# A DLRM tower: the products inside pairs of fields in quarters of the array, with six kernel slots

### Which function is being tuned?

```python
e = jnp.stack([tbl_0[ids[:, 0]], ..., tbl_31[ids[:, 31]]], axis=1)
rows, cols = np.triu_indices(32, k=1)
p, q = e[:, rows, :], e[:, cols, :]
pij = jnp.einsum('bpe,dpe,bpd->bp', p, kernel, q)
z = pij @ W.T + b
h = jnp.concatenate([z, dense_ctx], axis=1)
h = jnp.maximum(h @ W_top1 + b_top1, 0.0)
h = jnp.maximum(h @ W_top2 + b_top2, 0.0)
y = h @ W_top3
```

### What was edited?

The inner steps become four full ones, each for two neighbouring quads, and two lone ones a piece in place of four. A lone step covers eight pairs: for each four of them, four 64 x 64 products in the four quarters of the array, of which each reads one half (even or odd field) of one pair. VectorE multiplies all 128 partitions with `lone_sb`, into which four DMAs a piece put the other field of each pair. A piece has 62 steps, 31 groups and 31 loads. The inner groups stand at other places in the order, one batch of each piece has three groups, GpSimd folds from group 97 of 124 (98 of 128 before), which is 24 folds for 27, and there are six kernel slots for eight.

```diff
-INNER_STEPS = []
-for _half in (QUAD_ORDER[0:4], QUAD_ORDER[4:8]):
-    for _two in (_half[1::-1], _half[3:1:-1]):
-        INNER_STEPS += [[(kind, 2 * q, 2 * q + 1) for q in _two] for kind in ("full", "lone")]
+INNER_STEPS = [[("full", 2 * q, 2 * q + 1) for q in QUAD_ORDER[_at + 1:_at - 1 if _at else None:-1]]
+               for _at in range(0, QUADS, 2)]
+INNER_STEPS += [[("lone", j) for j in js] for js in ((2, 3), (0, 1))]
...
-GROUP_ORDER = _quads[:1] + _inners[:1] + _quads[1:6] + _inners[1:2] + _quads[6:26] + _inners[2:] + _quads[26:]
+GROUP_ORDER = _quads[:6] + _inners[:1] + _quads[6:26] + _inners[1:] + _quads[26:]
...
-KERNEL_SLOTS = 8
+KERNEL_SLOTS = 6
...
-POOL_FOLDS_FROM = 98
+POOL_FOLDS_FROM = 97
...
-BATCHES = [(piece, (g, g + 1)) for piece in range(PIECES) for g in range(0, GROUPS, 2)]
+BATCH_STARTS = (0, 2, 4, 6, 9, 11, 13, 15, 17, 19, 21, 23, 25, 27, 29, GROUPS)
+BATCHES = [(piece, tuple(range(g, end))) for piece in range(PIECES) for g, end in zip(BATCH_STARTS, BATCH_STARTS[1:])]
...
+            def move_lone(k):
+                piece = TAKES[k][0]
+                if piece > 0:
+                    sp.wait_ge(product_ready, LAST_LONE_STEP + 1 + len(PIECE_STEPS) * (piece - 1))
+                sp.wait_ge(take_copied, k + 1)
+                for r in range(2):
+                    for c in range(2):
+                        sp.dma_start(lone_sb[EMB * c:EMB * (c + 1), :, r, :],
+                                     pairs_sb[EMB * (1 - r):EMB * (2 - r), piece % 2, 2 * r + c::4, :]
+                                     ).then_inc(lone_moved, 16)
...
-                    made = inner_products(piece, g, i, 0, 2)
-                    nc.vector.tensor_tensor(made[EMB:P], inner[EMB:P, :, 0, :],
-                                            pairs_sb[EMB:P, home, m:last_m + 1:last_m - m, :], ALU.mult)
-                    nc.vector.tensor_tensor(made[0:EMB], inner[0:EMB, :, 1, :],
-                                            pairs_sb[0:EMB, home, n:last_n + 1:last_n - n, :], ALU.mult
+                    _, j = units[0]
+                    dve.wait_ge(lone_moved, 16 * 4 * (piece + 1))
+                    made = inner_products(piece, g, i, 0, 4).rearrange("p (u c) w -> p u c w", c=2)
+                    nc.vector.tensor_tensor(made, inner[:, :, :, :], lone_sb[:, j:j + 2, :, :], ALU.mult
                                             ).then_inc(product_ready, 1)
...
+                    if kind == "lone":
+                        for r, c in ((0, 0), (1, 0), (0, 1), (1, 1)):
+                            rows = slice(EMB * r, EMB * (r + 1))
+                            last = matmul(bank_pair(FILL_OF_STEP[k])[EMB * c:EMB * (c + 1), r, columns],
+                                          kernels[rows, load % KERNEL_SLOTS, at + EMB * c:at + EMB * (c + 1)],
+                                          pairs_sb[rows, piece % 2, 4 * m + 2 * r + c, :], start=True, stop=True,
+                                          tile_position=(EMB * r, EMB * c))
+                        continue
```

More of the change, by code:

```diff
@@ L64 @@
 STEPS = [(piece, *step) for piece in range(PIECES) for step in PIECE_STEPS]
+LAST_LONE_STEP = max(k for k, step in enumerate(PIECE_STEPS) if step[2][0][0] == "lone")
 GROUP_END = {(step[0], step[1]): k for k, step in enumerate(STEPS)}
@@ L71 @@
 INNER_ROW = 4 * (QUAD_GROUPS - (ROW_TILES - 1) * POSITIONS)
-INNER_TILES = [(k, i) for k, units in enumerate(INNER_STEPS) for i in range(4 if units[0][0] == "full" else 2)]
+INNER_TILES = [(k, i) for k, units in enumerate(INNER_STEPS) for i in range(4)]
 INNER_SERIAL = {tile: d for d, tile in enumerate(INNER_TILES)}
@@ L113 @@
 LAGS = {None: 3, "dve": 4, "pool": 6}
-BATCHES = [(piece, (g, g + 1)) for piece in range(PIECES) for g in range(0, GROUPS, 2)]
+BATCH_STARTS = (0, 2, 4, 6, 9, 11, 13, 15, 17, 19, 21, 23, 25, 27, 29, GROUPS)
+BATCHES = [(piece, tuple(range(g, end))) for piece in range(PIECES) for g, end in zip(BATCH_STARTS, BATCH_STARTS[1:])]
+BATCH_OF_GROUP = {(piece, g): b for b, (piece, groups) in enumerate(BATCHES) for g in groups}
 BATCH_END = [GROUP_END[piece, groups[-1]] for piece, groups in BATCHES]
@@ L132, in batch_that_frees @@
     old = GROUPS * piece + g - GROUP_BUFFERS
-    return old // 2 if old >= 0 else None
+    return BATCH_OF_GROUP[old // GROUPS, old % GROUPS] if old >= 0 else None
 def last_group_of_tile(piece, tile):
@@ L141, in last_group_of_tile @@
         g = GROUP_ORDER.index(("quads", POSITIONS * (tile + 1) - 1))
-    return GROUPS // 2 * piece + g // 2
+    return BATCH_OF_GROUP[piece, g]
 def step_pairs(k):
     pairs = set()
-    for kind, a, b in STEPS[k][3]:
-        pairs |= {a, 2 * b, 2 * b + 1} if kind == "quad" else {a, b}
+    for kind, *of in STEPS[k][3]:
+        if kind == "quad":
+            pairs |= {of[0], 2 * of[1], 2 * of[1] + 1}
+        else:
+            pairs |= set(of) if kind == "full" else set(range(4 * of[0], 4 * of[0] + 4))
     return pairs
@@ L211 @@
 for _k, (_piece, _pairs) in enumerate(TAKES):
-    if _piece > 0:
+    if _piece > 0 or _pairs[0] == 0:
         _load = next(load for load in range(KERNEL_SLOTS, LOADS)
@@ L265, in dlrm_tower @@
         quads_sb = sb("quads_sb", [P, 2, QUADS, 2, WIDTH])
+        lone_sb = sb("lone_sb", [P, FPAIRS // 4, 2, WIDTH])
         kernels = sb("kernels", [P, KERNEL_SLOTS, LOAD_COLS])
@@ L322, in dlrm_tower @@
         lookup_tables_loaded = sem("lookup_tables_loaded")
+        lone_moved = sem("lone_moved")
         one_hot_made = sem("one_hot_made")
@@ L441, in move_quads @@
                                      ).then_inc(quads_moved[pairs[0] // 2 // QUADS_A_TAKE], 16)
+            def move_lone(k):
[8 more added lines that the diff above has]
+                                     ).then_inc(lone_moved, 16)
             for load in range(KERNEL_SLOTS, LOADS):
                 for k in QUADS_BEFORE_LOAD.get(load, []):
-                    move_quads(k)
+                    if TAKES[k][0] > 0:
+                        move_quads(k)
+                    if TAKES[k][1][0] == 0:
+                        move_lone(k)
                 sp.wait_ge(filled, FILL_OF_STEP[last_step_of_load(load - KERNEL_SLOTS)] + 1)
@@ L603, in _ @@
                 inner = bank_pair(FILL_OF_STEP[k]).rearrange("p c (u w) -> p u c w", w=WIDTH)
-                kind, m, n = units[0]
-                _, last_m, last_n = units[-1]
+                kind = units[0][0]
                 if i == 0 and batch_that_frees(piece, g) is not None:
@@ L610, in _ @@
                 if kind == "quad":
+                    _, m, n = units[0]
                     if piece == 0 and n == QUADS - 1:
@@ L621, in _ @@
                 elif kind == "full":
+                    _, _, n = units[0]
+                    _, _, last_n = units[-1]
                     second = pairs_sb[:, home, n:last_n + 1:last_n - n, :].unsqueeze(2)
@@ L743, in reduce_inners @@
                 for step in range(GROUP_STEPS * k, GROUP_STEPS * (k + 1)):
-                    for i in range(4 if INNER_STEPS[step][0][0] == "full" else 2):
+                    for i in range(4):
                         d = INNER_SERIAL[step, i]
@@ L826, in _ @@
                 for i in range(2):
-                    kind, m, n = units[i % len(units)]
+                    kind, m, *_ = units[i % len(units)]
                     at = STEP_COLS * (k % STEPS_A_LOAD) + P * i
+                    columns = slice(WIDTH * i, WIDTH * (i + 1))
+                    if kind == "lone":
[6 more added lines that the diff above has]
+                        continue
                     for chunk in range(2):
                         rows = slice(EMB * chunk, EMB * (chunk + 1))
-                        moving_pair = n if kind == "lone" and chunk == 1 else m
-                        last = matmul(bank_pair(FILL_OF_STEP[k])[:, chunk, WIDTH * i:WIDTH * (i + 1)],
+                        last = matmul(bank_pair(FILL_OF_STEP[k])[:, chunk, columns],
                                       kernels[rows, load % KERNEL_SLOTS, at:at + P],
-                                      pairs_sb[rows, piece % 2, moving_pair, :], start=True, stop=True,
+                                      pairs_sb[rows, piece % 2, m, :], start=True, stop=True,
                                       tile_position=(EMB * chunk, 0))
@@ L880, in lay_out @@
         step = GROUP_STEPS * k + i
-        for u, (kind, m, n) in enumerate(units):
+        for u, (kind, *of) in enumerate(units):
+            m, n = of if kind != "lone" else (of[0], None)
             if kind == "quad":
@@ L897, in lay_out @@
             else:
[L898 to L901, removed]
+                for r in range(2):
+                    for c in range(2):
+                        pair = 4 * m + 2 * r + c
+                        moving, second = 2 * pair + r, 2 * pair + 1 - r
+                        stream[at, r, :, u, EMB * c:EMB * (c + 1)] = weights(moving, second)
```

(1 more changed line is left out.)

### What did one profiled run look like?

The page is one execution under the profiler, slowest core; times in us unless marked ns, Lnnn a source line. Parts: engine busy times, 40 slices in busy tenths (PEclk is TensorE's granted clock), DMA queues, the critical chain, the costliest instruction groups (busy, mean ns, idle before and its releaser), DMA issues.

```text
span 440.7 us, 9477 instructions
## 1 busy us (share of the span) xinstructions
PE 422.5 (96%) x4038; PEld 282.5 (64%) x4038; DVE 324.8 (74%) x319; ACT 38.3 (9%) x67; POOL 308.3 (70%) x283
## 2 busy tenths in 40 slices
PE   0989999999999899999999999999999999999997
PEld 0456677676777676776767667676777777654442
DVE  0517877778789889898897989999899989970000
ACT  1121011010000000000100010101000100001213
POOL 4777777777777777777777777777789999940000
PEclk9979999999999999999999999999999999999999
DMA  6253664344455454644553556454554353000000
GB/s 175 80 137 100 192 161 116 100 123 123 114 142 168 137 146 123 168 123 129 160 166 108 155 137 165 123 165 124 148 167 120 114 149 101 21 1 1 1 0 0
DMA packets 37255, 51.64 MB, mean 117 GB/s; under 512 B 8584, under 2 KB 16002, under 8 KB 37214
## 3 DMA queue, kind: packets, MB, share of 16 engines
q1 hardware_dynamic: 28356, 41.93, 31.6%
q0 software_dynamic: 8064, 8.27, 9.8%
q10 hardware_dynamic: 794, 0.84, 0.7%
HBM read 44.46 MB, written 0.00 MB: 101 GB/s over the span
## 4 chain that ended last, share of the span: by engine, by line
PE 89%; DVE 5%; issue 2%; DMA 2%; SPq 1%; ACT 1%; DVEq 0%; ACTq 0%
PE banks L833 50%; PE row_sums L735 19%; PE banks L783 6%; PE banks L709 4%; PE banks L794 3%; PE row_sums L750 3%; PE banks L683 2%; DVE products L618 2%; DMA quads_sb<-in_w_rows 2%; PE banks L694 1%; DVE products L630 1%; PE banks L718 1%; DVE products L624 1%; DVE products L579 1%; SPq L438 1%
## 5 line engine op out<-in xcount | busy, mean ns | idle before, releaser
L472 POOL DMA_INDIRECT gathered<-in_tbl,ids_sb x252 | 245.1, 973 | 81.5 <-issue 72.3
L618 DVE TENSOR_TENSOR products<-banks,quads_sb 128x1024 f32<-128x1024 f32 x224 | 260.1, 1216 | 47.0 <-PE banks L833 33.9
L833 PE MATMUL banks<-pairs_sb,kernels 64*128 64x256 f32 x2048 | 247.4, 388 | 2.6 <-ACT pairs_sb L496 1.4
L833 PEld LDWEIGHTS banks<-pairs_sb,kernels 64*128 64x128 f32 x2048 | 191.1, 188 | 56.4 <-issue 27.3
L735 PE MATMUL row_sums<-products,quad_selector 128*32 128x256 f32 x1456 | 91.0, 383 | 0.0
L479 POOL TENSOR_TENSOR products<-products 128x1024 f32<-128x1024 f32 x27 | 63.0, 2366 | 7.4 <-DVE products L618 7.2
L735 PEld LDWEIGHTS row_sums<-products,quad_selector 128*32 128x32 f32 x1456 | 41.1, 109 | 39.3 <-DVE products L618 10.6
L496 ACT ACTIVATE pairs_sb<-banks 128x256 f32<-128x256 f32 (+1 forms) x28 | 18.4, 659 | 181.6 <-PE banks L709 156.3
L783 PE MATMUL banks<-sums,w_head 128*128 128x512 f32 x64 | 27.9, 594 | 0.0
L643 DVE COPY quads_sb<-banks 1x128 f32<-1x128 f32 x2 | 0.6, 288 | 29.4 <-PE banks L806 29.4
L709 PE MATMUL banks<-identity_sb,gathered 128*128 128x128 f32 x126 | 20.0, 287 | 2.2 <-DVE products L618 1.1
(11 more groups left out here) (36 smaller groups left out, 75.5 us busy)
## 6 DMA issues: line engine op xcount, KB each, us to landing
kernels<-in_kernel_stream SPq DMA_DIRECT2D x128, 256.0 KB
quads_sb<-pairs_sb SPq DMA_DIRECT2D x96, 64.0 KB
gathered<-in_tbl,ids_sb POOLq DMA_INDIRECT x252, 2.9
quads_sb<-in_w_top SPq DMA_DIRECT2D x1, 512.0 KB, 6.8
quads_sb<-in_w_rows SPq DMA_DIRECT2D x1, 512.0 KB, 8.6
w_top_sb<-in_w_top SPq DMA_DIRECT2D x1, 512.0 KB
products<-in_tbl ACTq DMA_DIRECT2D x2, 250.0 KB
quads_sb<-pairs_sb SPq DMA_DIRECT2D x8, 32.0 KB
```

Source lines behind the costliest of these rows:

```text
L472: nc.gpsimd.indirect_dma_start(gathered[:, cell // 2, t, cell % 2, EMB * odd:EMB * (odd + 1)], None, tables[field], bass.IndirectOffsetOnA ...
L618: nc.vector.tensor_tensor(quad_products(piece, g)[:, :, i, :, :], inner[:, :, :, :], second.to_broadcast([P, 2, 2, WIDTH]), ALU.mult).then ...
L833: last = matmul(bank_pair(FILL_OF_STEP[k])[:, chunk, WIDTH * i:WIDTH * (i + 1)], kernels[rows, load % KERNEL_SLOTS, at:at + P], pairs_sb[r ...
```

### How fast was the old version?

| | before |
|---|---|
| median of 3 runs | 442.14 us (442.12 to 442.55) |
| the profiled execution: its time, its span | 442.76 us, 440.7 us |
| busy: TensorE, VectorE, GpSimd, ScalarE | 422.5, 324.8, 308.3, 38.3 us |
| granted TensorE clock, mean | 0.991 |
| steps' matmuls (L833), sums (L735, L750), head (L783) busy | 247.4, 105.3, 27.9 us |
| gathers on GpSimd (L472) | 252, 245.1 us busy |
| kernel loads | 128 of 256 KB |
| DMA | 51.64 MB, mean 117 GB/s |

### What did the forecast say?

The prediction took TensorE's busy time as the limit in pieces 1 and 2. Steps, sums, VectorE's products and gathers summed as 442.1 - 7.3 + 1.4 - 1 + 0.5 = 435.7 us, range 432.5 to 440.

### Did it help?

| | before | after |
|---|---|---|
| median | 442.13 us (4 runs, 441.27 to 442.55) | 436.87 us (4 runs, 436.44 to 438.52) |
| profiled execution: time, span | 442.76, 440.7 us | 436.44, 434.6 us |
| TensorE busy | 422.5 us | 412.5 us |
| VectorE busy | 324.8 us | 312.5 us |
| GpSimd busy | 308.3 us | 302.4 us |

What follows compares the result with a forecast made beforehand.

Steps and rivals of the forecast that it cites:

- TensorE's steps and sums: TensorE over the whole kernel: eight steps dropped return 7.3 us, sums of three groups no longer folded cost +1.4 us.
- TensorE is the limit.: Pieces 1 and 2, 120 to 220 us: TensorE busy 98.58 of 100 us, VectorE 88.63, so TensorE's time counts.
- A lone step costs what an old one costs: New lone steps: four quarters run in parallel, sixteen matmuls cost about 0.93 us, so eight dropped steps return 7.3 us.
- Gathers keep their pace; +0.5 us: GpSimd's gathers: take at 316.65 moves to about 310.5, its last gather issued near 306; +0.5 us booked.
- The smaller terms: Beside the steps: +1.4 us for sums, about -1 us for VectorE's half-height products, +0.5 us for gathers; loads should fit.
- The sums: Three groups fewer folded on GpSimd, eight sums instructions each on TensorE, 24 x 58 ns = +1.4 us.
- VectorE's half-height products: Early in piece 0: products like one of 0.69 us hold TensorE up; losing them gives about -1 us.
- The rival for slower: Six slots: loads behind twelve moves late, TensorE waits some 3 us in each of four pieces, serialized quarters; about 448 us; slower 0.09.
- The twelve transfers: Moves ahead of kernel loads: twelve take 7.7 us to issue, eight 5.13; a load's lead is 13.8 us, should fit.

### Why was the prediction right, and where two of its steps were not?

The forecast was 435.7 us, 6.4 us faster; measured were 436.87 us, 5.3 us faster. The direction and the size hold, but two terms of the sum were too small, what the gathers cost by about 2 us and what VectorE gives by about 1.3, and these two errors partly cancelled; so the total is in part luck.

**The main cause.** The changed kernel is faster mainly because TensorE has eight steps fewer, and it is only 5.3 us faster because GpSimd's stream of gathers holds it. Both are shown by a run. With every lone matmul of the changed kernel issued twice, which gives TensorE back the time of eight steps (some 7.6 us), it took 440.97 us, 4.1 more (3.6 among runs with a mean clock of 1.0). With four gathers (5.0 us of GpSimd) taken out of the changed kernel it took 431.69 us, 5.2 less. The kernel before had already lost 2.2 us to the gathers: without the same four it took 439.7 us in place of 441.89. So without them the change is worth 8.0 us (439.7 to 431.69), and with them 5.3. The two kernels begin the sums of GpSimd's first folds at 331.6 and 332.2 us, both behind a last gather that ends at 327 us in either; only behind that point does the changed one run shorter, 102.4 us in place of 109.1, with 44 steps left for 50. Four of these six steps were moved ahead of that point, since the folds start later in the last piece.

The 8.0 us divide as follows. In the kernel before without the four gathers, one VectorE product a lone step in place of two of half height took the time from 439.7 to 437.38 us: about 2.3 us are VectorE's relief. The other 5.7 us, from 437.38 to 431.69, are TensorE's steps and sums, which the forecast put at 7.3 - 1.4 = 5.9; TensorE's busy time differs by as much between the traces of these two kernels (419.0 and 413.1 us). With the gathers in, 2.7 us of the 8.0 are lost. These are differences of medians, some of them between runs made at different times, and each can be off by about 1 us.

**"TensorE is the limit."** True of the stretch from 120 to 220 us of the trace, too simple for the kernel. There TensorE was busy 98.58 of 100 us and waited for no gather; but a table of waits tells who waits, not how near the next engine is. In the kernel before, two folds were ready at about 331.8 us for sums that began at 331.6. With the four gathers taken out of the kernel before, it took 439.7 us in place of 441.89, so GpSimd already held TensorE in part of its executions.

**"A lone step costs what an old one costs"**, argued from the look-up and the sums, which share the array by columns, and put at 0.93 us: right. It takes 0.945 us; two lone steps take 1.89 us where two ordinary ones take 1.93, so eight steps fewer are worth about the 7.3 us forecast. The steps' busy time fell by 7.7 us between the two profiled executions, but two early steps of the old one ran at the lower clock, 2.08 and 2.10 us in place of 1.06; against a trace of the old steps at the full clock (245.6 us) it fell by 5.9.

**"Gathers keep their pace; +0.5 us"**: this is the step that failed. The stream did keep its pace, 1.25 us a gather, but TensorE had moved ahead and waited 1.66 us at 37, 2.92 at 204 and 1.47 us for folds at 332, 6.1 us in the trace and 5.2 by the run without four gathers. As the kernel before already lost 2.2 us to the gathers, the change lost some 3 us more by these two runs (2.7 by the difference of 8.0 and 5.3), where 0.5 was booked. The forecast priced one take only, that of 316.65 us, which at 309.51 indeed waited for nothing. The other takes and the first folds were left out, though all of them hang on the same stream.

**The smaller terms** erred in the other direction. The sums were put at +1.4 us for three groups that are no longer folded; their busy time rose by 0.6, and that of the sums of the inner products, left out of the forecast, fell by 2.3 us (about 1.1 from start to start). VectorE's half-height products were put at 1 us in the first piece alone. With the four gathers out of the way, replacing them by one product in the kernel before was worth about 2.3 us over all pieces; in the traces, TensorE's waits for VectorE fell from 2.7 us before to 0.3 after. TensorE's busy time fell by 10.0 us between the two profiled executions, but only by 6.2 against the trace of the kernel before at the full clock (418.7 us, with four gathers less and the same matmuls), close to the 5.9 of the terms.

**The rival for slower**, loads that come late with six slots behind twelve moves: did not come. After the change TensorE's matmuls wait for no kernel load and its weight loads once, for 0.4 us; with the lone matmuls issued twice the matmuls waited 0.3 us for one. The twelve transfers take 5.2 + 3.5 us to issue, a microsecond more than the 7.7 forecast, and fit. The sum of that rival was off too: 12 us of waits and the 7.3 us on top of 435.7 make 455 us, not 448.

Two things stay open: how much of the time the new order of the inner groups gives or costs by itself, and how much the later start of the folds gives. Neither was tried alone. The order has a part in the wait at 204 us: that take moved 12.7 us ahead while the one before it moved 6.7.

### What carries over to other kernels?

Before pricing work taken off the busiest engine, find the engine that feeds it at a fixed pace and write down, for every point where the two meet, how early the feed is; the smallest of these is all that can be gained ahead of that point, unless the change moves the point itself. Work taken away behind the last meeting point counts in full: here that was the stretch behind GpSimd's first folds. To test such a limit, take a little off the feed and see whether the time moves one for one.

### What did the runs show of the hardware?

A wait can cost more than its length. In the kernel before with one product a lone step, TensorE was busy 0.45 us of the 4 us up to 330; the granted clock was then 0.50, the lower of its two levels (1.2 of 2.4 GHz), from 330 to 336 us, and four steps took 5.39 us in place of 3.72. That is 1.7 us of the 2.7 by which this kernel, in which only VectorE was relieved, is slower than the kernel before. The Trainium skill, "TensorE: Matmul & The Clock Gate", Part 1, says that the gate lets through half or all of the clock's pulses, by how busy the engine has been; on the two levels the trace agrees, with 0.50 and 1.00 and mixtures only in windows that hold a change.

The same instructions do not always meet that. In the profiled execution of before the granted clock was 0.50 from 27 to 33 us, and 0.72 on average from 24 to 36, where TensorE has waits of 0.30 and 0.47 us at the first takes. With four gathers less the trace shows the same waits there, and the clock stayed at 1.00; what decides is open. Over 19 other executions of this kernel its mean over the span was between 0.991 and 1.0. With the four gathers less the executions at a mean clock of 1.0 and at 0.991 differ by 3 us (medians of 439.5 and 442.6 us), in the kernel before only by 1 us (441.71 and 442.8). That GpSimd's pace takes in most of it there fits these numbers, but is argued.
